# Two fp16 convolution stages: strips aligned when loaded, GpSimd's difference and VectorE's copies by turns, and mixing ten groups behind

## What was changed

Both conv16_phase stages are written anew, and three smaller things change with them.

- The load puts partitions 96 to 127 one row earlier into the tile, by a DMA of their own, so ScalarE writes each output with one instruction for 128 partitions. In l1 a further DMA later reads these 32 partitions again, aligned as the final addition needs them.
- High and low part lie in one tile, up[:, 0] and up[:, 1]. VectorE copies both with one instruction into down. In l1 ScalarE makes the shifted copies of the high part and VectorE those of the low part; in l3 VectorE makes both.
- GpSimd's difference of a strip waits for VectorE's copies of the strip before (pad_ready), and the copies wait for the difference (lo_done). VectorE copies two strips ahead of the one that it finishes, not one.
- In l3 ScalarE moves the sums out of PSUM with a constant bias; VectorE then corrects the first and last column, and in the first and last strip of an image one row. In l1 VectorE still moves them, with 1024 columns an instruction and not 512.
- Statistics stay in place for the 8 strips of an image and are folded once an image; before, each strip copied them.
- The group scalars ahead of l1 and l3 move into conv16_phase, GpSimd clears the tiles in place of VectorE, and ScalarE starts before the weights are ready.
- The mixing follows 10 groups behind (LAG), and the mixing of two strips is put among VectorE's last steps of the transforms.

```diff
...
                 conv_phase(nc, B, t, keep, "l0", t["xr"], dram["x1"], (t["w0"],), COL_B0, tile_scale, tile_bias)
-            group_scalars(nc, B, keep, 0, dram["x1"], None)
             conv16_phase(nc, B, t, keep, "l1", dram["x1"], dram["x2"], (t["w1"],), None)
-            group_scalars(nc, B, keep, 1, None, COL_B1)
+            group_scalars(nc, B, keep, 1, COL_B1)
             fourier_phase(nc, B, t, keep, row_m, col_m, dram["x2"], dram["both"], dram["x3"])
-        group_scalars(nc, B, keep, 2, dram["x3"], None)
         conv16_phase(nc, B, t, keep, "l3", dram["x3"], dram["h"], (t["w3_p"], t["w3_d"]), COL_DWB)
         sample_phase(nc, B, t, keep, dram["x3"], dram["h"], t["out"])
 
...
     HALF = P // 2
     LB = 4
-    BODIES = B * STRIPS // LB
+    RB = LB if fused else STRIPS
+    ROWS = GS * PW
+    UP_ROWS = GS + 1
+    CHAIN = 6
...
-        raw = [sb(f"raw{k}", [P, GS + 2, W]) for k in range(LB)]
-        exact = [sb(f"exact{k}", [P, GS + 1, W]) for k in range(2)]
-        up_hi = [sb(f"up_hi{k}", [P, (GS + 1) * PW], FP16) for k in range(LB)]
-        up_lo = [sb(f"up_lo{k}", [P, (GS + 1) * PW], FP16) for k in range(LB)]
-        down_hi = [sb(f"down_hi{k}", [P, GS * PW], FP16) for k in range(LB)]
-        down_lo = [sb(f"down_lo{k}", [P, GS * PW], FP16) for k in range(LB)]
+        raw = [sb(f"raw{k}", [P, UP_ROWS, W]) for k in range(RB)]
+        exact = [sb(f"exact{k}", [P, UP_ROWS, W]) for k in range(2)]
+        up = [sb(f"up{k}", [P, 2, UP_ROWS * PW], FP16) for k in range(LB)]
+        down = [sb(f"down{k}", [P, 2, ROWS], FP16) for k in range(LB)]
...
+            def load(b, s):
+
+                k, r = s % LB, s % RB
+                for first, last, above in ((0, 3 * C, 0), (3 * C, P, 1)):
+                    skip = 1 if above and s == 0 else 0
+                    count = UP_ROWS - (1 if (s == 0 and above) or (s == STRIPS - 1 and not above) else 0)
+                    at = 1 + s * GS - above + skip
+                    sp.dma_start(raw[r][first:last, skip:skip + count, :], src[bass.ds(b, 1), first:last, at:at + count, :]
+                                 .rearrange("a p g w -> (a p) g w")).then_inc(loaded[k], 16)
+
+            def realign(b, s):
+                sp.dma_start(raw[s % RB][3 * C:P, 0:GS, :], src[bass.ds(b, 1), 3 * C:P, 1 + s * GS:1 + (s + 1) * GS, :]
+                             .rearrange("a p g w -> (a p) g w")).then_inc(old_loaded[s % LB], 16)
...
         def _(act):
+            act.wait_ge(to_act, turn + 1)
+            nc.scalar.activation(a[:, :], a[:, :], ACT.Sqrt).then_inc(from_act, 1)
+
+            def normalise(b, s, n, u2):
+                k = s % LB
+                act.wait_ge(loaded[k], (b * 2 + (Z * 2 + s // LB + 1)) * 32)
+                act.wait_ge(tile_done[k % 2], u2 + (Z * STRIPS + 3))
+                act.wait_ge(lo_done, n + (N0 + 1))
+                act.sem_inc(act_passed, 1)
+                for out in (inside(up[k][:, 0, :]), exact[k % 2][:, :, :]):
+                    nc.scalar.activation(out, raw[s % RB][:, :, :], ACT.Identity, bias=n_bias[:, bass.ds(b, 1)],
+                                         scale=n_scale[:, bass.ds(b, 1)]).then_inc(up_done, 1)
+
+            def shift_hi(s, n):
+
+                k = s % LB
+                act.wait_ge(whole, n + (N0 + 1))
+                for part in (slice(0, C), slice(3 * C, P)):
+                    ins = nc.scalar.activation(down[k][part, 0, :], up[k][part, 0, PW:PW + ROWS], ACT.Identity)
+                ins.then_inc(shifted_hi, 1)
+
+            def evict(b, s):
+                h = s % 2
+                act.wait_ge(stored[h], (b * (STRIPS // 2) + (Z * (STRIPS // 2) + s // 2)) * 16 + 1)
+                act.wait_ge(stat_w, b * STRIPS + (N0 + s - 1))
+                for j in range(2):
+                    act.wait_ge(tile_done[h], b * STRIPS + (Z * STRIPS + s // 2 * 2 + 6 + j))
+                    nc.scalar.activation(res[h][:, j * 1024:(j + 1) * 1024],
+                                         ps[:, h, 2 * j:2 * j + 2, :].rearrange("p j n -> p (j n)"), ACT.Identity,
+                                         bias=size[:, 6:7], scale=size[:, 4:5]).then_inc(taken[h], 1)
+
+            def body(b, last):
+                after = None if last else act.snap(b + 1)
+                for s in range(STRIPS):
+                    n, s3, later = ahead(b, s, 3)
+                    if not (last and later):
+                        normalise(after if later else b, s3, n, b * STRIPS + (s + 3) // 2 * 2)
+                    n, s2, later = ahead(b, s, 2)
+                    if not fused and not (last and later):
+                        shift_hi(s2, n)
+                    if fused:
+                        evict(b, s)
+
...
-            with act.Fori(0, BODIES) as m:
-                b = act.snap(m // (STRIPS // LB))
-                for k in range(LB):
-                    n = m * LB + k
-                    act.wait_ge(loaded[k], (m + (M0 + 1)) * 16)
-                    act.wait_ge(strip_done, n + (N0 + 1))
-                    act.wait_ge(lo_done, n + (N0 + 1))
-                    act.sem_inc(act_passed, 1)
-                    for out in (inside(up_hi[k][:, :]), exact[k % 2][:, :, :]):
-                        for first, last, off in ((0, 3 * C, 1), (3 * C, P, 0)):
-                            ins = nc.scalar.activation(out[first:last, :, :], raw[k][first:last, off:off + GS + 1, :],
-                                                       ACT.Identity, bias=n_bias[first:last, bass.ds(b, 1)],
-                                                       scale=n_scale[first:last, bass.ds(b, 1)])
-                        ins.then_inc(up_done, 1)
+            strips(act, body)
...
         def _(pool):
-            with pool.Fori(0, BODIES) as m:
-                for k in range(LB):
-                    n = m * LB + k
-                    pool.wait_ge(up_done, n * 2 + (N0 * 2 + 2))
-                    pool.sem_inc(pool_passed, 1)
-                    nc.gpsimd.tensor_tensor(inside(up_lo[k][:, :]), exact[k % 2][:, :, :], inside(up_hi[k][:, :]),
-                                            ALU.subtract).then_inc(lo_done, 1)
+            for k in range(LB):
+                nc.gpsimd.memset(up[k][:, :, :], 0.0).then_inc(cleared, 1)
+
+            def low(b, s):
+                n, k = b * STRIPS + s, s % LB
+                pool.wait_ge(pad_ready, n + (N0 + 1))
+                pool.wait_ge(up_done, n * 2 + (N0 * 2 + 2))
+                pool.sem_inc(passed, 1)
+                nc.gpsimd.tensor_tensor(inside(up[k][:, 1, :]), exact[k % 2][:, :, :], inside(up[k][:, 0, :]),
+                                        ALU.subtract).then_inc(lo_done, 1)
+
+            with pool.Fori(0, B) as b:
+                for s in range(STRIPS):
+                    low(b, s)
...
+                    n, k, h = b * STRIPS + s, s % LB, s % 2
+                    pe.wait_ge(pad_ready, n + (N0 + 2))
+                    if not fused:
+                        pe.wait_ge(shifted_hi, n + 1)
+                    pe.wait_ge(taken[h], b * STRIPS + (Z * STRIPS + s // 2 * 2 + 1))
...
+                        if j % 2:
+                            ins.then_inc(tile_done[h], 1)
...
-            for k in range(LB):
-                for tile in (up_hi, up_lo):
-                    link(nc.vector.memset(tile[k][:, :], 0.0))
+            link(nc.vector.tensor_scalar(n_scale[:, :], keep["scale"][:, :], UP, None, ALU.mult))
+            link(nc.vector.tensor_scalar(n_bias[:, :], keep["bias"][:, :], UP, None, ALU.mult))
+            if not fused:
...
-            def below(n, k):
-
-                dve.wait_ge(up_done, n * 2 + (N0 * 2 + 1))
-                nc.vector.tensor_copy(down_hi[k][:, :], up_hi[k][:, 0:GS * PW]).then_inc(whole_done, 1)
+            def below(b, s):
+
+                n, k = b * STRIPS + s, s % LB
                 dve.wait_ge(lo_done, n + (N0 + 3))
-                nc.vector.tensor_copy(down_lo[k][:, :], up_lo[k][:, 0:GS * PW]).then_inc(whole_done, 1)
-                dve.wait_ge(whole_done, n * 2 + (N0 * 2 + 2))
+                edge = {0: (slice(3 * C, P), slice(0, PW)), STRIPS - 1: (slice(0, C), slice(ROWS, ROWS + PW))}.get(s)
+                if edge:
+                    nc.vector.memset(up[k][edge[0], :, edge[1]], 0.0).then_inc(edge_done, 1)
+                    dve.wait_ge(edge_done, b * 2 + (Z * 2 + (1 if s == 0 else 2)))
+                nc.vector.tensor_copy(down[k][:, :, :], up[k][:, :, 0:ROWS]).then_inc(whole, 1)
+                dve.wait_ge(whole, n + (N0 + 1))
+                kinds = slice(0 if fused else 1, 2)
                 for part in (slice(0, C), slice(3 * C, P)):
-                    nc.vector.tensor_copy(down_hi[k][part, :], up_hi[k][part, PW:(GS + 1) * PW])
-                    ins = nc.vector.tensor_copy(down_lo[k][part, :], up_lo[k][part, PW:(GS + 1) * PW])
+                    ins = nc.vector.tensor_copy(down[k][part, kinds, :], up[k][part, kinds, PW:PW + ROWS])
                 ins.then_inc(pad_ready, 1)
```

(113 more changed lines are left out.)

244 lines of the change are left out of this document (120 added, 124 removed).

## What the kernel has to compute

```python
def _L1_conv_ref(x, W, b):                      # layer 1; layer 0 is a tiled norm, PReLU and a 3x3 convolution
    out = jax.lax.conv_general_dilated(x, W, window_strides=(1, 1), padding=((1, 1), (1, 1)), ...)
    return out + b[None, :, None, None]
...                                             # layer 2: fractional Fourier transform of every image,
    out = jnp.concatenate([jnp.abs(Y), jnp.angle(Y) / PI], axis=1)
    out = jnp.einsum('oc,bchw->bohw', w, out)   # magnitude and angle mixed over the channels
...                                             # layer 3: 1x1 projection, then a depthwise 3x3 convolution
    out = jnp.einsum('oi,bihw->bohw', proj_w[:, :, 0, 0], x) + proj_b[None, :, None, None]
    h = jax.lax.conv_general_dilated(out, dw_w, ..., feature_group_count=C) + dw_b[None, :, None, None]
    ...                                         # batch norm, GELU, offsets, bilinear sampling of x
```

## The kernel as it stood

| what | value |
|---|---|
| median time of three runs | 11121.72 us (11120.0 to 11123.93) |
| the profiled execution's own time | 11121.33 us |
| its span | 11119.5 us |
| TensorE matmul, busy | 9198.8 us (83%) |
| VectorE, busy | 9422.3 us (85%) |
| ScalarE, busy | 7815.3 us (70%) |
| GpSimd, busy | 5039.8 us (45%) |
| DMA: mean rate | 227 GB/s |

### Profiler output for the unedited kernel

The page is one execution under the profiler, slowest core; times in us unless marked ns, Lnnn a source line. Parts: engine busy times, 40 slices in busy tenths (PEclk is TensorE's granted clock), DMA queues, the critical chain, the costliest instruction groups (busy, mean ns, idle before and its releaser), DMA issues. The chain is left out here.

```text
span 11119.5 us, 143241 instructions
## 1 busy us (share of the span) xinstructions
PE 9198.8 (83%) x47174; PEld 3902.8 (35%) x47174; DVE 9422.3 (85%) x10470; ACT 7815.3 (70%) x5265; POOL 5039.8 (45%) x1615
## 2 busy tenths in 40 slices
PE   0499996888879999999999999995688876666665
PEld 0133332444434444444444444442344432222222
DVE  8777777999967888888888888885799988888888
ACT  0477776999947777777777777773799975555555
POOL 2377774444412222222222222220344449999998
PEclk6799998999999999999999999997899997777777
DMA  9666665666624666666666666666566668777776
GB/s 368 233 229 229 229 229 190 242 240 242 236 80 132 211 207 207 208 209 209 208 209 209 209 211 211 211 211 234 214 243 241 243 231 285 274 274 273 273 274 228
DMA packets 776599, 2528.61 MB, mean 227 GB/s; under 512 B 62064, under 2 KB 464880, under 8 KB 596208
## 3 DMA queue, kind: packets, MB, share of 16 engines
q1 hardware_dynamic: 776560, 2528.15, 66.5%
HBM read 1579.99 MB, written 947.91 MB: 227 GB/s over the span
## 5 line engine op out<-in xcount | busy, mean ns | idle before, releaser
L1469 PE MATMUL ft_psb<-col_m,ft_zh 128*128 128x512 f16 x8192 | 2436.4, 379 | 0.0
L884 POOL TENSOR_TENSOR l_up_lo<-l_exact,l_up_hi 128x2304 f16<-128x2304 f32 x256 | 1129.6, 4413 | 1736.7 <-ACT l_exact L872 1736.7
L1200 PE MATMUL sp_ps<-sp_h,sp_woff 128*128 128x512 f32 x2048 | 1230.7, 756 | 744.6 <-DVE sp_res L1256 737.1
L1527 POOL CAST ft_xh<-ft_raw 128x2048 f16<-128x2048 f32 x128 | 241.8, 1889 | 3478.8 <-DVE ft_raw L1624 3478.8
L911 PE MATMUL l_ps<-l_up_hi,l_w_hi 128*64 128x512 f16 x3072 | 1193.3, 388 | 441.0 <-DVE l_down_lo L982 440.4
L1469 PE MATMUL ft_psb<-col_m,ft_zl 128*128 128x512 f16 x4096 | 1552.4, 379 | 0.0
L658 PE MATMUL l_ps<-l_pad,l_wt 128*64 128x512 f32 x6144 | 1320.8, 593 | 37.7 <-POOL l_pad L559 37.7
L872 ACT ACTIVATE l_up_hi<-l_raw,l_n_bias,l_n_scale 96x2304 f16<-96x2304 f32 (+1 forms) x512 | 1182.1, 2309 | 192.7 <-DMA l_raw<-x_dram 117.9
L1458 PE MATMUL ft_psa<-row_m,ft_xh 128*128 128x512 f16 x4096 | 1222.6, 380 | 57.0 <-DVE ft_zl L1618 39.4
L1618 DVE SCALAR_TENSOR_TENSOR ft_zl<-ft_psa,ft_zh 128x1024 f16<-128x1024 f32 x512 | 624.2, 1219 | 695.4 <-ACT ft_zh L1539 695.4
L911 PE MATMUL l_ps<-l_down_hi,l_w_hi 128*64 128x512 f16 x3072 | 1194.1, 389 | 0.0
(11 more groups left out here) (271 smaller groups left out, 20928.2 us busy)
## 6 DMA issues: line engine op xcount, KB each, us to landing
l_raw<-x_dram SPq DMA_DIRECT2D x256, 1280.0 KB, 7.3
x_dram<-l_res SPq DMA_DIRECT2D x256, 1024.0 KB, 4.8
ft_pair<-both_dram SPq DMA_DIRECT2D x256, 1024.0 KB, 7.9
l_raw<-in_xr SPq DMA_DIRECT2D x128, 1280.0 KB, 7.2
xs_raw<-in_xr SPq DMA_DIRECT2D x128, 1024.0 KB, 4.8
ft_raw<-x_dram SPq DMA_DIRECT2D x512, 256.0 KB, 8.4
both_dram<-ft_mg SPq DMA_DIRECT2D x512, 256.0 KB, 7.2
both_dram<-ft_an SPq DMA_DIRECT2D x512, 256.0 KB, 3.4
```

Source lines behind the costliest of these rows:

```text
L884: nc.gpsimd.tensor_tensor(inside(up_lo[k][:, :]), exact[k % 2][:, :, :], inside(up_hi[k][:, :]), ALU.subtract).then_inc(lo_done, 1)
L1200: ins = nc.tensor.matmul(ps[:, half, a, j, :], woff[:, a, :], hb[k][:, at:at + 512], start=True, stop=True)
L1469: ins = nc.tensor.matmul(ps_b[:, i % 2, pc, :], z[i][:, wc, im * W + pc * P:im * W + (pc + 1) * P], col_m[:, half, wc, 1 - im:3 - im, :].r ...
L1527: nc.gpsimd.tensor_copy(xh[k][:, :, :, :], raw[k][:, :, :, :]).then_inc(xh_ready, 1)
```

## Expected

The prediction took VectorE and ScalarE both to bound l1 and l3, at about 9.7 us a strip. Savings of 110 + 83 + 40 + 30 = 263 us gave 10860 us, between 10740 and 11000.

## On the chip

Change in run time: -3.5%.

The changed kernel takes 10727.78 us, the median of four runs (10718.35 to 10741.83), against 11122.83 us before: a ratio of 0.9646, 95% interval 0.9629 to 0.9663, so 395 us less. The prediction had said 10860 us, between 10740 and 11000: the right direction, but 132 us too little gain, and the time lies just under the range.

What follows compares the result with a forecast made beforehand.

Steps and rivals of the forecast that it cites:

- ScalarE's time goes by columns and one instruction for 128 partitions halves it: In l1 and l3, ScalarE's four activations of 2.30 us a strip, 9.2 us, were to fall to 4.6 us.
- l1 comes to 8.85 us a strip with ScalarE as its limit, 110 us saved: In l1, ScalarE at 8.85 us with waits, VectorE about 8.2 us; 0.85 us x 128 strips saved, 110 us.
- in l3 the turns of difference and copies bind: In l3, difference of 4.41 us, six copy pieces of up to 0.69 us and short hops: 8.6 us a strip.
- the row corrections of the first and last strip may stall for most of a difference: In l3, VectorE's row corrections, two strips in eight, may stall behind GpSimd's difference: 9.05 us in the mean, 83 us saved.
- The strongest way to slower: In l3 the column correction loses to GpSimd every strip: about 11.4 us, 215 us lost; without l1 gain 11270 us; slower 0.10.
- merged setups save some 20 us each, 40 in all: At the nearly idle starts of l1 and l3, merged setups were to save some 20 us each, 40 in all.
- the mixing saves 30 us: Behind the transforms, two strips of mixing moved forward save 27 us less their loop cost; with the overlap 30 in all.

## Afterwards

### Why the prediction was wrong, and what made the gain

The main cause of the 395 us: in both fp16 convolution stages a strip had been held by two engines at once, VectorE with 9.4 us and ScalarE with 9.2 us of work in a period of 9.7. The change takes both down, to 7.7 and 8.3 us in l1 and to 6.7 and 6.7 in l3, and it keeps GpSimd's difference and VectorE's copies apart. That made l1 159 us and l3 135 us shorter, 293 of the 380 us by which the two profiled spans differ.

No one part does it alone. With ScalarE halved in the kernel before and nothing else changed, the kernel took 11702 us in place of 11119: GpSimd then starts its difference earlier, and a VectorE copy of 0.69 us that is issued behind it takes 4.44. With the whole change but without the one wait that orders the two, the kernel took 11034 us, 306 us more than with it, nearly all in l3, where a strip went from 8.67 to 10.76 us. There the difference (4.41 us) and nearly all of VectorE's work come one after the other; with turns, the statistics (2.48 us) run beside the difference. The two stages differ in this: without the wait l1 keeps 138 of its 159 us, which it owes to the work moved and merged, while l3 is 132 us longer than before the change.

The Trainium skill's page "SBUF — State Buffer", section "Who interferes with whom", says that VectorE's fast copies share a pair of ports with GpSimd, and that whichever is issued first holds it for its whole instruction while the other blocks fully. The trace agrees: the copy issued behind the difference ended 0.55 us after it, about a copy's length, and it was recorded as busy meanwhile.

Point by point:

- *That ScalarE's time goes by columns and one instruction for 128 partitions halves it*: right. The instruction for 128 partitions takes 2.29 to 2.31 us, as the ones for 96 and for 32 did.
- *That l1 comes to 8.85 us a strip with ScalarE as its limit, 110 us saved*: the size was off and the limit was another; it came to 8.53 us, 159 us saved. ScalarE's shifted copies of 2064 columns were put at 2.06 us, by the rate of the fp32 activations, and measured 1.91; its activations also overlap a little, so its real work is 8.24 us. What holds l1 are the transfers: the DMA share went from 0.66 to 1.00, which the prediction never looked at, and it is the load in two pieces, a part of the change, that fills the DMA engines. With half the columns of ScalarE's shifted copies left out l1 lost only 5 us; with that and the load in one DMA 61 us. ScalarE is the next limit, close behind: without the second read of 32 partitions l1 lost 21 us, and then ScalarE was 99.5% busy.
- *That in l3 the turns of difference and copies bind*: right. With one shifted copy left out l3 fell from 1110 to 1000 us, TensorE's own 7.8 us a strip.
- *That in l3 the row corrections of the first and last strip may stall for most of a difference, 9.05 us in the mean over 8.6 for a plain strip, 83 us saved*: this is the step that failed, and the largest miss. l3 took 8.67 us, 135 us saved. The forecast makes it 1.8 us for each row correction; without them l3 was 9.9 us shorter, 0.31 us each. They win their race with the difference: GpSimd starts 0.27 us behind the copies, VectorE has by then done its column correction and issued the row correction 0.02 us ahead, and it is the difference that takes longer, 4.67 us in place of 4.41. The margin is thin, and what one more small instruction ahead of it would do was not tried. The plain strip was 8.45 us in place of 8.6: the copies take 3.74 us and not six times 0.69, since 4128 columns in one copy take 1.24 us, while the hand-overs cost 0.31 us, more than the 0.05 that was put in for them. The strongest way to slower in the prediction, the race lost in every strip with 11.4 us a strip, did not happen; the run without turns, at 10.76 us, shows that its size was about real.
- *That merged setups save some 20 us each, 40 in all*: right in size, 19.9 and 20.5 us.
- *That the mixing saves 30 us*: 24.5 us at the end of the transforms, which themselves took 2.4 us longer.
- *Not foreseen*: from the last convolution matmul to the next stage's first, the two stages also became 12.6 us shorter each (47.3 to 34.7 and 28.1 to 15.5 us). The prediction has no term for it. Before, VectorE folded the statistics of sixteen images in a row there, 14.23 us; now one fold is left there, 1.02 us.

So the forecast had 110 + 83 + 40 + 30 = 263 us where the trace has 159 + 135 + 40 + 22 + 25, less 1.6 us in the first and the last stretch, 379.5 in all.

### What to carry to other kernels

Where GpSimd and VectorE both work from SBUF in a strip, put their instructions that exclude each other into a fixed order, with VectorE's work that does not (statistics, moves out of PSUM) beside GpSimd's; and before an upstream engine is made faster, ask whether GpSimd's start will then fall on VectorE's copies. When a load is split by partitions to save an engine's time, read the DMA share of the stage as well, and try the load whole: the transfers may be the next limit. Work an engine's time per strip out from its busy time in a window, not from the sum of its durations, which overlap; and set the mean of a group beside its undisturbed length, since busy time can hold waits.

### What the runs showed of the hardware

- A VectorE instruction that waits for GpSimd's is recorded as busy: copies of 1.24 us with 4.78, of 0.69 us with 4.44. A busy share near 100% can thus be a wait, and the mean of a group beside its undisturbed length shows it. It holds the other way round too: in 31 of 31 strips of l3 in which a VectorE row correction of 0.42 us was issued 0.01 to 0.02 us ahead of GpSimd's difference, the difference took 4.67 to 4.69 us, and 4.41 in the others.
- In l1 the same bytes fill the DMA engines when a strip's load comes as 96 and 32 partitions (share 1.00 at 293 GB/s), and do not as one of 128 (0.87 at 310 GB/s); in l3 the share is 0.87 with the split load and 0.70 with the whole one, at 254 and 255 GB/s. The Trainium skill's page "SBUF — State Buffer", section "Can I just issue two DMAs to hit both halves?", says that only a transfer over all 128 partitions reaches all the memory's DMA ports and that two transfers are not fused. That the split costs something agrees with these runs; which ports a transfer reached, no run here shows.
- ScalarE's copy of 2064 columns of fp16 took 1.91 us over 32 partitions, its activations of 2304 columns of fp32 2.29 to 2.31 us: 0.93 and 1.0 ns a column. A copy of 1032 columns took 1.06 us, so by an estimate from the two copies some 0.2 us do not go by columns.
